# Softmax sums by four 32-column tiles of ones, inverses spread by DMA, norms on ScalarE: one change to a two-attention kernel

## The chip, the cores and the metric

One Trainium2 chip, all eight cores. Each core runs the same program on one of the eight batch elements (1024 tokens of 128 features, float32), and no core talks to another. The metric is the device time of the slowest core in microseconds.

## The reference

Two blocks, each with a LayerNorm ahead of it and one behind it, each added to its input. First a causal attention with 8 heads of 64 and rotary positions:

```python
def _L0_attn_ref(x, Wq, Wk, Wv, Wo):
    q, k, v = ...                       # 8 heads of 64
    q = apply_rope(q); k = apply_rope(k)
    scores = einsum('bhqd,bhkd->bhqk', q, k) * D ** -0.5
    scores = where(causal, scores, -inf)
    attn = einsum('bhqk,bhkd->bhqd', softmax(scores, -1), v)
    return attn.transpose(0, 2, 1, 3).reshape(b, t, H * D) @ Wo.T
```

then an attention of 8 heads of 16 without a mask, whose tokens fall into 4 groups ("experts") of 256. Group e uses only the first 128 / 2^e features of its normalised tokens, and only as many of the output:

```python
for e in range(4):
    xn = _layernorm(x[:, e * n:(e + 1) * n, :], norm_w, norm_b)
    m = d // 2 ** e
    xm = xn[..., :m]
    qs.append(einsum('bnm,dm->bnd', xm, q_w[:, :m]) + q_b)     # k and v the same
...
    out = einsum('bnm,om->bno', attn_out[:, sl, :m], o_w[:m, :m]) + o_b[:m]

x = x + _layernorm(attn1(_layernorm(x)))
x = x + _layernorm(ffn(_layernorm(x)))
```

## The kernel before

The work is cut into named items; each item is a short run of instructions on up to four engines (PATH, lines 222 to 228: P TensorE, A ScalarE, V VectorE, G GpSimd, S the DMA queue of SyncE). A list scheduler in the file (list_schedule, L435) orders the items of every engine before the program is built. It starts, again and again, the item that can start first, and among those that can, the one with the most work behind it. The costs are in TIME (L229), the latencies between engines in LATENCY, and two tables of numbers (PULL, L547, and SLACK) bend the priorities. So the order in each engine's queue comes from tables of numbers. Eight PSUM banks hold results: a ring of six that nearly every item takes one of, and two ("attn") that the second matmul of an attention sums into.

First attention: 8 steps (STEPS), a step being one pair of heads for one half of the queries (512). Steps 0 to 3 are the first half, 4 to 7 the second, which has twice the keys. For each step n:
- rot (L973, L1409), split (L1127, L1430) and stack (L778): queries and keys are projected, rotated, split into a high and a low part of fp32r and put into place by four DMAs each. SyncE issues them.
- max1 (L983, L1436) and top1: scores for the row maxima, reduced on VectorE one block of 128 queries at a time; the maxima go back as an extra row of the queries, by DMA (L832).
- unit1 (L878, L1107, L1246): scores again, minus the maximum, Exp on ScalarE into probs, and on GpSimd the running sum of the blocks of keys into acc.
- pv1 (L897): probs times values, 64 columns of the array a head, into one of the two attn banks. pv1 of step n+2 uses the bank of step n again and waits for scale of step n.
- the softmax sums. sum1 (L1001): 8 matmuls with a tile of acc as the weights (128 columns) and one column of ones moving, so that the sums come out with the queries on partitions; VectorE takes their reciprocals (L1450, 128 x 8). turn1 (L1009) turns them, ScalarE copies (L1177); repeat (L1013) spreads each row over 64 partitions by 8 matmuls with only 8 rows; ScalarE copies the result to ot (L1232), and scale (L1451) multiplies the attn bank by it. Each float32 matmul is two instructions in the trace.

Then oproj (L1022), and between the blocks the chain oproj, stats, norm, x1, stats, norm, xnT for each half of the tokens. stats (L1360) is a few short VectorE instructions; GpSimd raises the variance to -1/2 (L1302); norm (L1381) is four VectorE instructions of 128 x 128 that subtract the mean and multiply by rstd. resid (L1526, L1162) does the same normalisation with another epsilon on ScalarE, with a bias nmr = -mean * rstd that VectorE works out.

Second attention: proj2 (L1032) projects with only the first 128, 64, 32 or 16 rows of features, in two matmuls of 256 tokens, v2p (L1039) in four of 128, with the same rows. The parts go into place by up to 8 DMAs an item (L820). max2 (L1047, L1486), unit2 (L914), pv2 (L927: four heads side by side, 32 columns of the array each) run in five blocks (half of the queries, half of the keys, group of heads). finish: o2T, aoT, resid, fproj, stats f, norm f, add, store. The second half of the queries of the second attention has only 6 strips.

The lines on the sums, in job of TensorE:

```python
for h in range(2):
    for t in range(HT):
        last = mm(m[:, HT * h + t:HT * h + t + 1], acc[:, n % 2, h, t * P:(t + 1) * P], ones[:, 0:1],
                  start=True, stop=True)
```

## Time and profile before

| | us |
|---|---|
| median of 3 runs | 343.98 (342.31 to 345.4) |
| the profiled execution, its own time | 342.69 |
| its span, slowest core (core 4) | 341.2 |
| spans of the eight cores | 330.5 to 341.2 |

The span runs from a core's first instruction to its last. The profile is of core 4: 6075 instructions. Busy time of TensorE is modelled for matmuls that overlap, so 100% busy does not say that the array runs at its peak. PEclk is the clock that was granted to TensorE: 1.0 is 2.4 GHz, 0.5 is 1.2 GHz. In the chain of waits a row is: start in us, length in us, what. PE is TensorE, ACT ScalarE, DVE VectorE, POOL GpSimd, SPq the queue in which SyncE issues DMAs.

### The profile page before, as it was taken

The numbers are of one execution on the slowest core, as the hardware profiler recorded it, in microseconds if no ns is written. First come the engines' busy times: TensorE is split into PE (matmuls) and PEld (weight loads), VectorE is DVE, ScalarE is ACT, GpSimd is POOL, SyncE is SP. The second block draws the span as 40 slices with busy tenths as digits, with TensorE's granted clock in tenths as the row PEclk, the third lists the DMA queues.
The fourth block names the chain that finished last, engine by engine and source line by source line (L and its number), as shares of the span: only waits on it lengthen the run. The fifth ranks groups of instructions, "written<-read, shape, count | busy, mean of one in ns | idle before, by whom it ended". The sixth has DMA issues, their size and how long they took to land.

```text
span 341.2 us, 6075 instructions; the slowest of 8 cores (330.5 to 341.2 us)
## 1 busy us (share of the span) xinstructions
PE 295.4 (87%) x1594; PEld 188.5 (55%) x1594; DVE 178.8 (52%) x389; ACT 122.6 (36%) x235; POOL 123.8 (36%) x146
## 2 busy tenths in 40 slices
PE   0478679999999999989989999999997799699860
PEld 0366566867676755755555644645772473345440
DVE  6673846565577452147863347223445216867154
ACT  1325114331432224233342334353136742077730
POOL 5232326671536158846830048568003000000011
PEclk9989959989899789978995579999679757899995
DMA  5918684807040120304042330000000032000002
GB/s 137 290 26 192 153 190 111 182 14 177 2 92 4 38 57 0 75 19 92 4 94 53 74 84 9 2 1 4 2 0 2 10 77 63 2 0 2 1 2 62
DMA packets 14611, 20.49 MB, mean 60 GB/s; under 512 B 3068, under 2 KB 6834, under 8 KB 14578
## 3 DMA queue, kind: packets, MB, share of 16 engines
q1 hardware_dynamic: 14578, 20.10, 25.2%
q8 instruction: 15, 0.25, 0.3%
q14 instruction: 18, 0.15, 0.1%
HBM read 3.81 MB, written 0.52 MB: 13 GB/s over the span
## 4 chain that ended last, share of the span: by engine, by line
PE 70%; DVE 9%; DMA 7%; issue 5%; SPq 3%; ACT 3%; POOL 2%; DVEq 0%; POOLq 0%; ACTq 0%
PE attn L909 10%; PE ring L993 8%; PE ring L891 8%; PE ring L981 6%; PE ring L892 5%; PE ring L1019 5%; PE attn L942 5%; PE ring L1007 4%; PE ring L1055 4%; PE ring L1037 4%; DMA steps<-hilo 4%; PE ring L922 3%; DMA mask<-mask_in_dram 3%; DVE mx L1486 2%; PE ring L1027 2%
## 5 line engine op out<-in xcount | busy, mean ns | idle before, releaser
L1124 ACT ACTIVATE probs<-ring 128x512 f32<-128x512 f32 (+1 forms) x140 | 76.7, 574 | 103.5 <-PE ring L894 49.6
L1268 POOL TENSOR_TENSOR probs<-probs 128x256 f32<-128x256 f32 (+2 forms) x64 | 58.2, 917 | 15.5 <-ACT probs L1124 12.6
L1441 DVE TENSOR_REDUCE mx<-ring 128x1 f32<-128x512 f32 x64 | 37.0, 588 | 34.9 <-PE ring L993 17.3
L1486 DVE TENSOR_REDUCE mx<-ring 128x1 fp32r<-128x512 f32 x60 | 38.4, 685 | 26.4 <-PE ring L1055 26.1
L1302 POOL TENSOR_TENSOR rstd<-var,neghalf 128x4 f32<-128x4 f32 (+1 forms) x8 | 9.4, 1172 | 95.3 <-DVE var L1377 95.3
L909 PE MATMUL attn<-probs,v 128*64 128x512 f32 (+3 forms) x192 | 41.6, 526 | 1.1 <-ACT probs L1124 1.1
L1281 POOL TENSOR_TENSOR rqk<-rtmp 128x256 f32<-128x256 f32 x32 | 24.1, 757 | 46.8 <-DVE rtmp L1419 41.8
L1261 POOL TENSOR_TENSOR probs<-probs 128x384 f32<-128x384 f32 (+1 forms) x16 | 18.4, 1151 | 43.5 <-ACT probs L1124 33.0
L993 PE MATMUL ring<-k,steps 128*128 128x512 f32 (+2 forms) x64 | 29.0, 471 | 5.6 <-DMA steps<-hilo 5.5
L891 PE MATMUL ring<-steps,k 128*128 128x512 f32 (+2 forms) x64 | 29.8, 466 | 0.0
L1419 DVE TENSOR_TENSOR rtmp<-ring,rope 128x512 f32<-128x512 f32 x32 | 21.8, 688 | 10.8 <-PE ring L981 7.8
L892 PE MATMUL ring<-steps,k 128*128 128x512 f32 (+2 forms) x64 | 25.2, 394 | 0.0
L942 PE MATMUL attn<-probs,v 128*32 128x256 f32 (+1 forms) x176 | 20.1, 518 | 5.0 <-ACT probs L1124 4.5
L981 PE MATMUL ring<-y0t,qs 128*128 128x256 f32 x64 | 22.0, 344 | 0.0
L993 PEld LDWEIGHTS ring<-k,steps 128*128 128x128 f32 x64 | 14.2, 222 | 13.9 <-issue 13.5
L1441 DVE TENSOR_REDUCE m<-ring 128x1 f32<-128x128 f32 (+3 forms) x32 | 14.8, 485 | 13.1 <-PE ring L996 13.0
L981 PE MATMUL ring<-y0t,wqk_lo 128*128 128x256 f32 x64 | 19.9, 311 | 0.0
L981 PE MATMUL ring<-qs 128*128 128x256 f32 x64 | 19.9, 310 | 0.0
L891 PEld LDWEIGHTS ring<-steps,k 128*128 128x128 f32 x64 | 14.0, 219 | 8.2 <-issue 7.9
L1019 PE MATMUL ring<-rrow,ident 8*64 8x128 f32 x128 | 16.5, 330 | 0.0
L996 PE MATMUL ring<-identb,maskt 128*128 128x128 bf16 x64 | 16.1, 251 | 0.0
L909 PEld LDWEIGHTS attn<-probs,v 128*64 128x64 f32 x192 | 10.6, 138 | 9.9 <-issue 7.3
(129 smaller groups left out, 497.7 us busy)
## 6 DMA issues: line engine op xcount, KB each, us to landing
steps<-hilo SPq DMA_DIRECT2D x24, 256.0 KB, 3.9
steps<-hilo SPq DMA_DIRECT2D x24, 128.0 KB, 3.6
k<-hilo SPq DMA_DIRECT2D x8, 256.0 KB, 3.7
rope<-rope_in_dram SPq DMA_DIRECT2D x2, 512.0 KB, 9.0
k<-hilo SPq DMA_DIRECT2D x8, 128.0 KB, 3.7
k<-hilo SPq DMA_DIRECT2D x16, 64.0 KB, 2.0
steps<-hilo SPq DMA_DIRECT2D x16, 64.0 KB, 2.0
ot<-wqk_dram SPq DMA_DIRECT2D x1, 768.0 KB, 11.0
```

Source lines behind the costliest of these rows:

```text
L891: mm(d, kx[:, 0, key], q[:, 0, m0:], start=True, stop=False)
L892: last = mm(d, kx[:, 1, key], q[:, 1, m0:], start=False, stop=True)
L909: last = mm(O[n % 2][D1 * h:D1 * h + D1, q0:], v1[:, kb, (2 * p + h) * D1:(2 * p + h + 1) * D1], probs[:, SLOT_OF[u], c0:c0 + HALF - q0], ...
L942: return mm(O[k % 2][32 * row:32 * row + 32, 0:columns], v2[:, kb, h, :], probs[:, SLOT_OF[UNIT_AT[own + (u,)]], c0:c0 + columns], start=f ...
L981: last = mm(m[:, part * HALF // 2:(part + 1) * HALF // 2], ws[:, p, "qk".index(w), part, :], y[:, t0:t0 + HALF // 2], start=(k3 == 0), sto ...
L993: last = mm(m[:, 0:multiplied], qq[:, n % NQ, h, 0, qb * P:(qb + 1) * P], keys(n, h, b)[:, 0, 0:multiplied], start=True, stop=True)
L1019: last = mm(m[D1 * h:D1 * h + D1, t * P:(t + 1) * P], ident[0:2 * HT, row:row + 1].to_broadcast([2 * HT, D1]), rrow[:, n % 2, :], start=Tr ...
L1124: nc.scalar.activation(probs[:, SLOT_OF[u], c0:c1], bank_of(item)[:, c0:c1], ACT.Exp, scale=SCALE1 if item[0] == "unit1" else SCALE2).then ...
L1268: add(a[:, q0:], a[:, q0:], probs[:, SLOT_OF[u], c0:c0 + HALF - q0], ALU.add).then_inc(sum_done, 1)
L1281: add(rqk[:, k % 2, cols], t[:, 0, :], t[:, 1, :], ALU.add).then_inc(rope_done, 1)
L1441: last = V.tensor_reduce(dst[:, HT * h + qb:HT * h + qb + 1], m[:, 0:w], AX_X, ALU.max)
L1486: last = V.tensor_reduce(mx2[:, a, b, strip:strip + 1], m[:, :], AX_X, ALU.max)
```

## The change

1. Sums. sum1 is now four matmuls: the weights are the 128 x 32 tile of ones, and 256 columns of acc move; each goes to another 32 columns of the array (two heads, two quarters of the queries), and the sum stands on 32 partitions at once. VectorE takes the reciprocal of 128 x 256 into a new buffer, inverse. turn1 and repeat are gone, with their two copies on ScalarE. In their place is spread, 8 DMAs of 32 x 256 from inverse into ot, issued by SyncE; scale waits for them.
2. Norms. Every norm runs on ScalarE as four ACTIVATE with scale rstd and bias nmr, and nmr is worked out on GpSimd, by a second instruction behind the power. VectorE's normalise and the VectorE part of resid are gone. x1 and add now wait for ScalarE.
3. proj2 is one matmul of 512 columns with all 128 rows, v2p four with all 128 rows. xnT scales by live_wb, the norm weights with zeros where a group's features end, in two ACTIVATE of 256 columns instead of one of 512; GpSimd makes live_wb with 8 small instructions in consts.
4. TIME, PULL and SLACK have other numbers, so every queue has another order.

```diff
 def divide(n):
-    return [("sum1", n), ("turn1", n), ("repeat", n), ("scale", n)]
+    return [("sum1", n), ("spread", n), ("scale", n)]
...
-    "split": (0.64, 0.92), "stack": (1.8,), "sum1": (0.88, 0.24), "turn1": (0.24, 0.28), "repeat": (0.94, 0.62),
+    "split": (0.64, 0.92), "stack": (1.8,), "sum1": (0.55, 1.64), "spread": (2.6,),
...
-SLACK, RESERVED = 1.12, 1
+SLACK, RESERVED = 1.43, 1
...
+                if k == "spread":
+
+                    n = item[1]
+                    sp.wait_ge(vec_done, after("vec_done", ("sum1", n)))
+                    if half_of(n):
+                        sp.wait_ge(m_ready, after("m_ready", ("oproj", 0)))
+                    else:
+                        sp.wait_ge(vec_done, after("vec_done", WSPLITS[PAIRS - 1]))
+                    for h in range(2):
+                        for q in range(2):
+                            row = 32 * (2 * h + q)
+                            for to in (D1 * h, D1 * h + 32):
+                                sp.dma_start(ot[to:to + 32, pair_of(n), QUARTER * q:QUARTER * q + QUARTER],
+                                             inverse[row:row + 32, n % 2, :]).then_inc(spread1[n], 16)
...
                     for h in range(2):
-                        for t in range(HT):
-                            last = mm(m[:, HT * h + t:HT * h + t + 1], acc[:, n % 2, h, t * P:(t + 1) * P], ones[:, 0:1],
-                                      start=True, stop=True)
-                if k == "turn1":
...
+                        for q in range(2):
+                            row = 32 * (2 * h + q)
+                            last = mm(m[row:row + 32, 0:QUARTER], ones[:], acc[:, n % 2, h, QUARTER * q:QUARTER * q + QUARTER],
                                       start=True, stop=True, skip_group_check=True)
...
-                    for e in range(2):
-                        wid, t0 = width(HT * c + 2 * e), HALF * c + HALF // 2 * e
-                        last = mm(m[:, e * HALF // 2:(e + 1) * HALF // 2], w2d_sb[0:wid, "qk".index(w), g, :],
-                                  xnt[0:wid, t0:t0 + HALF // 2], start=True, stop=True)
+                    last = mm(m[:, :], w2d_sb[:, "qk".index(w), g, :], xnt[:, half(c)], start=True, stop=True)
...
+                if k in ("norm", "resid"):
+
+                    n, c = ("y", item[1]) if k == "resid" else item[1:]
+                    src, dst = {"x": (x1, ya), "proj": (ya, ya), "y": (x1, ya), "xn": (x1, xn), "f": (ya, ya)}[n]
+                    act.wait_ge(pow_done, after("pow_done", ("stats", stats_for(n), c)))
+                    form = int(n != "y")
                     for t in range(HT * c, HT * c + HT):
...
+                        last = nc.scalar.activation(dst[:, t, :], src[:, t, :], ACT.Identity,
+                                                    scale=rstd[:, form, t:t + 1], bias=nmr[:, form, t:t + 1])
...
+                pool.wait_ge(powered, powers.index(item) + 1)
+                add(nmr[:, which, tiles(c)], less[:, which, tiles(c)], rstd[:, which, tiles(c)], ALU.mult)\
                     .then_inc(pow_done, 1)
...
-                        dve.wait_ge(m_ready, after("m_ready", ("turn1", n - 2)))
-                    last = V.reciprocal(rsum[:, n % 2, :], m[:, 0:2 * HT])
+                        dve.wait_ge(spread1[n - 2], SPREAD1)
+                    last = V.reciprocal(inverse[:, n % 2, :], m[:, 0:QUARTER])
```

Three places in the order. The first is TensorE's queue at the last step of the first attention, before (L1007 is sum1, L1012 turn1, L1019 repeat, L1027 oproj; L1055 is max2, L922 unit2, L1066 top2):

```order
L909 MATMUL attn<-probs,v 64x128 x2
L1055 MATMUL ring<-k,qs 128x512 x2
L1007 MATMUL ring<-ones,probs 128x1 x8
L1066 MATMUL ring<-ident,mx 16x128
L1012 MATMUL ring<-ident,rsum 8x128
L1055 MATMUL ring<-k,qs 128x512 x2
L1019 MATMUL ring<-rrow,ident 64x128 x8
L1055 MATMUL ring<-k,qs 128x512 x3
L922 MATMUL ring<-qs,k 128x512
L1055 MATMUL ring<-k,qs 128x512
L1027 MATMUL ring<-wo_sb,ot 128x128 x16
```

and with the change (L1020 is sum1, L1050 max2, L934 unit2, L954 pv2, L1061 top2):

```order
L1020 MATMUL ring<-probs,ones 32x256 x4
L1050 MATMUL ring<-k,qs 128x512 x2
L934 MATMUL ring<-qs,k 128x512
L1050 MATMUL ring<-k,qs 128x512
L934 MATMUL ring<-qs,k 128x512 x2
L1050 MATMUL ring<-k,qs 128x512
L934 MATMUL ring<-qs,k 128x512
L1050 MATMUL ring<-k,qs 128x512
L934 MATMUL ring<-qs,k 128x512
L1050 MATMUL ring<-k,qs 128x512
L934 MATMUL ring<-qs,k 128x512
L954 MATMUL attn<-probs,v 32x512 x4
```

oproj follows four rows later. Where one unit2 stood ahead of oproj there are now nine, and the first pv2.

The second place is SyncE's queue around the DMAs of the maxima of step 5, before (L794/795 queries, L798/799 keys, L832 maxima):

```order
L794 DMA steps<-hilo 64x2x512
L795 DMA steps<-hilo 64x512
L794 DMA steps<-hilo 64x2x512
L795 DMA steps<-hilo 64x512
L832 DMA steps<-mrow 1x4x128 x2
L798 DMA steps<-hilo 64x1024
```

and with the change (L792/793 queries, L796 keys, L830 maxima, L844 spread):

```order
L844 DMA ot<-inverse 32x256 x8
L792 DMA steps<-hilo 64x2x512
L793 DMA steps<-hilo 64x512
L792 DMA steps<-hilo 64x2x512
L793 DMA steps<-hilo 64x512
L844 DMA ot<-inverse 32x256 x8
L830 DMA steps<-mrow 1x4x128 x2
L796 DMA steps<-hilo 64x1024
```

The eight DMAs of a spread stand ahead of the queries, and again ahead of the maxima, which step 5 needs.

The third place is the end of ScalarE's queue, before (L1160 copies the last attn bank for fproj of the second half):

```order
L1160 COPY v<-attn 128x256
L1124 ACTIVATE probs<-ring 128x512 x5
L1232 COPY rope<-ring 128x512
L1124 ACTIVATE probs<-ring 128x512 x6
L1160 COPY v<-attn 96x256
```

and with the change (L1164 is norm):

```order
L1119 ACTIVATE probs<-ring 128x512 x5
L1220 COPY rope<-ring 128x512
L1119 ACTIVATE probs<-ring 128x512 x6
L1155 COPY v<-attn 96x256
L1164 ACTIVATE ya<-ya,nmr,rstd 128x128 x8
```

Both halves' last norms now stand behind that copy.

## Rows read from the trace of the kernel before

**Rows 1.** The page: TensorE's granted clock in 40 slices, tenths
```profile
PEclk9989959989899789978995579999679757899995
```

**Rows 2.** The page: the chain that ended last, by engine and by line
```profile
PE 70%; DVE 9%; DMA 7%; issue 5%; SPq 3%; ACT 3%; POOL 2%; DVEq 0%; POOLq 0%; ACTq 0%
PE attn L909 10%; PE ring L993 8%; PE ring L891 8%; PE ring L981 6%; PE ring L892 5%; PE ring L1019 5%; PE attn L942 5%; PE ring L1007 4%; PE ring L1055 4%; PE ring L1037 4%; DMA steps<-hilo 4%; PE ring L922 3%; DMA mask<-mask_in_dram 3%; DVE mx L1486 2%; PE ring L1027 2%
```

**Rows 3.** Windows: length, busy PE, PEld, DVE, ACT, POOL, then PEclk, DMA, GB/s
```profile
50.00:120.00 70.00, 70.00 (x451) 49.77 (x450) 41.68 (x78) 21.19 (x43) 33.83 (x50) 0.91 0.36 81
120.00:170.00 50.00, 49.03 (x265) 29.63 (x264) 24.25 (x55) 18.23 (x34) 34.99 (x31) 0.92 0.17 40
170.00:238.80 68.80, 66.90 (x306) 37.46 (x305) 29.80 (x52) 25.49 (x48) 32.61 (x35) 0.85 0.18 40
238.80:282.80 44.00, 39.13 (x186) 25.03 (x187) 16.42 (x48) 20.74 (x40) 3.19 (x4) 0.72 0.08 18
282.80:341.00 58.20, 42.03 (x248) 22.46 (x247) 34.52 (x89) 23.23 (x47) 2.02 (x2) 0.88 0.08 20
```

**Rows 4.** Groups by line: busy us, mean ns of one, idle before
```profile
L1019 PE MATMUL ring<-rrow,ident 8*64 8x128 f32 x128 | 16.5, 330 | 0.0
...
L1007 PE MATMUL ring<-ones,probs 128*128 128x1 f32 x128 | 15.4, 250 | 0.0
...
L1012 PE MATMUL ring<-ident,rsum 128*8 128x128 f32 x16 | 3.7, 322 | 0.3 <-DVE rsum L1450 0.3
```

**Rows 5.** The chain of waits: start us, us, what
```profile
91.62 1.50 PE ring L1019 x16
...
115.81 2.81 PE ring L1019 x16
...
238.81 1.93 PE ring L1007 x16
...
247.64 0.70 DVE ot L1456
...
267.29 1.10 PE ring L1037 x4
...
285.69 0.57 PE attn L942 x8
...
330.44 1.14 PE ring L1084 x8
```

**Rows 6.** Windows around a sum1 and its repeat; columns as in rows 3
```profile
112.00:115.00 3.00, 3.00 (x22) 2.52 (x23) 1.25 (x3) 0.87 (x2) 0.72 (x1) 0.97 0.01 3
...
116.00:121.00 5.00, 5.00 (x25) 4.38 (x25) 1.33 (x3) 1.76 (x3) 0.00 (x0) 0.50 0.64 138
...
180.00:200.00 20.00, 20.00 (x57) 11.06 (x56) 6.71 (x12) 6.06 (x11) 0.86 (x1) 0.50 0.33 74
```

**Rows 7.** All cores: span and mean granted clock of core 0 and core 4
```profile
core 0: 330.5 us, clock 0.919
...
core 4: 341.2 us, clock 0.868
```

**Rows 8.** VectorE's reciprocals L1450 and L1521: ns min/median/max, first and last start
```profile
L1450 DVE RECIPROCAL rsum<-ring x8: 207/207/208, 65.8 to 241.0; 128x8 f32<-128x8 f32 x8
...
L1521 DVE RECIPROCAL rz<-joined x2: 204/229/254, 315.0 to 320.2; 128x16 f32<-128x16 f32 x1, 128x8 f32<-128x8 f32 x1
```

**Rows 9.** SyncE's DMAs of 32 rows: issue ns; KB and us to landing
```profile
L820 SPq DMA_DIRECT2D qs<-hilo x20: 507/591/595, 187.6 to 278.4; - x20
...
qs<-hilo SPq DMA_DIRECT2D x10, 32.0 KB, 1.8
```

**Rows 10.** A norm's instruction on ScalarE and on VectorE, a small one of GpSimd: ns
```profile
L1167 ACT ACTIVATE ya<-x,nmr,rstd x8: 477/478/493, 172.1 to 265.4; 128x128 f32<-128x128 f32 x8
...
L1384 DVE TENSOR_SCALAR ya<-ya,mean,rstd x16: 335/342/1358, 156.6 to 337.3; 128x128 f32<-128x128 f32 x16
...
L1312 POOL TENSOR_SCALAR lowbias<-b2d_sb,parts x1: 293/293/293, 64.8 to 64.8; 128x2 f32<-128x2 f32 x1
```

125 lines of the change are left out of this document (46 added, 79 removed), and 49 rows, old and new, of tables (PATH, PULL).

## The prediction

> **What bounds the kernel now.** I read the cores first, then the chain that ended last, then windows by stretch, the groups by line, and last the single rows in which the change has its parts. The chain of waits is 70% TensorE [rows 2], and in it stand the very lines that the change takes away: repeat (L1019, 5%), sum1 (L1007, 4%) and proj2 (L1037, 4%). By windows [rows 3] TensorE is busy for 185.9 of the 188.8 us from 50 to 238.8 us, with VectorE at 95.7 us, ScalarE at 64.9 and GpSimd at 101.4. So in these 188.8 us, the first attention, TensorE is the bound, and a microsecond of matmul that goes there shortens the kernel if its neighbours can follow. From 238.8 on it is not: TensorE still shows 39.1 of 44.0 us, yet at a mean clock of 0.72; what lies there is a chain from the last sum1 over scale, oproj, two norms, proj2 and its DMAs to the next scores. The last 58.2 us are scores reduced on VectorE, Exp on ScalarE, and a tail on neither array nor clock.
>
> The second thing to see is the clock. PEclk is below 1 in slice after slice [rows 1]. The granted clock has two levels, 2.4 and 1.2 GHz, so a mean of 0.91 over 70 us is 0.09 x 2 x 70 = 12.6 us at the low one; the three stretches of the first attention [rows 3] give 12.6 + 8.0 + 20.6 = 41.2 us. What ran before the clock fell: from 112 to 115 us a sum1 (the clock is 0.97 there, with 22 matmuls in 3 us), and from 116 on it is 0.50, with the engine 100% busy throughout [rows 6]; from 180 to 200 us, behind another sum1 and with proj2, v2p and repeat in it, it is 0.50 for all 20 us. These are matmuls that move one column, or have 8 to 64 of 128 rows. The change takes out all of these kinds.
>
> The Trainium skill, "TensorE: Matmul & The Clock Gate" (Why this matters for your kernels), names gaps between bursts, in which TensorE is idle, as what brings the lower clock. By that rule the stretch from 116 us would not be there, since rows 6 show no gap ahead of it; and if gaps alone decided, the change would leave the 41.2 us as they are. That is the first rival below.
>
> **The change, part by part.**
>
> Sums on TensorE. Before, sum1, turn1 and repeat are busy for 15.4 + 3.7 + 16.5 = 35.6 us [rows 4]. The new sum1 is eight instructions (four matmuls, two each) of 32 columns with 256 moving: exactly the shape of a pv2 of 256 columns, which takes 0.57 us at 285.69 [rows 5]; that row also shows that four tiles side by side do overlap. Eight of them are 4.6 us. The difference is 31.0 us, 3.9 a step; of turn1's 0.46 us about half is a tail that other matmuls cover, so 3.6 a step. Seven of the eight steps lie before 238.8 us, on the bound: 25.4 us. The bounds of this term: repeat takes 1.50 us at the full clock and 2.81 at the low one [rows 5], so at the full clock throughout it is some 3 us less, 22; and not more than 7 x 3.9 = 27.
>
> The clock. Of the 41.2 us, 5.6 are two repeats, already counted; 35.6 remain. If they go to the full clock the gain is between nothing (the clock falls for another reason, or the time was latency) and half, 17.8 us. Between these the cores themselves give a price: core 0 has 0.081 x 2 x 330.5 = 53.5 us at the low clock, core 4 has 90.1, and core 0 is 10.7 us shorter [rows 7], 0.29 us for each of 36.6. I take that price: 10.3 us.
>
> VectorE. The reciprocal grows from 128 x 8 to 128 x 256. No such row is there; the nearest are 207 ns for 8 and 254 for 16 elements [rows 8], some 6.2 ns an element, which gives 1.75 us; the least is what scale needs, 0.70 for 512 columns [rows 5], so 0.35. I take 1.75, the reciprocals' own slope, + 1.54 a step, 12 us in all. Away go the norms, 32 instructions of 0.34 us (11 us) [rows 10], 8 of them in the first attention. There VectorE has 95.7 + 7 x 1.54 - 8 x 0.34 = 103.8 us of then some 155. The Trainium skill, "VectorE: DVE Perf Modes" (First, the fixed hardware budget), says that the reciprocal iterates a divide with a repeat count of 8. At its 0.96 GHz that is an estimate of 2.1 us for 256 elements; the rows' 6.2 ns are nearer to six cycles. By the page the eight would be 3 us more on VectorE, and the last one 0.4 us on the path.
>
> SyncE. A spread is 8 issues of 0.59 us, 4.7 us, and the last lands 1.8 us later, by DMAs of the same 32 KB [rows 9]. That is 38 us more in SyncE's queue. A spread waits for its reciprocal, and behind it wait, at step 5, the queries' DMAs and the maxima, which unit1 needs. What hides that: the stacks stand a step or more ahead, and TensorE has max1 of the next step between. If the cover is gone a step loses up to 1.75 + 4.7 = 6.5 us; if all is hidden, 0. I take 0.3 us a step, 2.1 in all, since TensorE's 188.8 us show waits of under 3 us altogether and max1 of the next step is there as now. scale comes later too, but the attn bank it frees is needed only two steps on.
>
> ScalarE and GpSimd. ScalarE loses 16 copies and gains 32 norm instructions of 0.48 us, 15 us, with 64.9 busy of 188.8 us: hidden but where a norm is on a path. GpSimd's product is bounded by 0.1 and 1.0 us; its nearest small instruction is 0.29 us [rows 10], and I take 0.4 with the wait. The 8 of live_wb are 2.3 us at some 65 us, where GpSimd is half idle: nothing, and 2 us if it were on the path. x1 and add wait for ScalarE instead of for nothing, one hop each.
>
> The chain behind the last sum1. Before: from 238.81 to the end of scale, 248.34, are 9.5 us [rows 5]. After: 0.57 + 1.75 + 4.7 + 1.8 + 0.7 = 9.5 and some 0.8 for hops: + 0.8. Nine unit2 stand ahead of oproj now; ScalarE does them inside those 10 us. Two norms: 4 x (0.48 - 0.34) + 0.4 each, + 1.9; xnT in two pieces + 0.2. Against it the clock: 0.28 x 2 x 44 = 24.6 us of this stretch are at the low one [rows 3], in which oproj and two of three proj2 lie; proj2 of 4 is 1.10 us at the full clock [rows 5], at the low one nearly twice that. On the path that is some 3 us. The 12 DMA issues ahead of the next scores stay. Net 0, between - 4 and + 5.
>
> proj2 and v2p move the same 512 columns with all rows: no time of their own, only the clock.
>
> The tail. Both last norms stand behind the last copy. fproj's matmuls end at 331.6 [rows 5], and VectorE took them at once; now it first waits for norm f of the first half (4 x 0.48 behind the copy at some 330.3) and adds (0.7), until 333: + 1.2. Then product and norm of the second half: + 0.4 + 0.55. Together + 2.2.
>
> The start: VectorE has 2.7 us of norms less ahead of the weights' split. - 0.5, between - 2 and + 1.
>
> Sum, on the profiled execution's own time of 342.7 (span 341.2 and 1.5 around it; the median of the runs is 1.3 higher, which I leave inside the range): 342.7 - 25.4 - 10.3 + 2.1 + 0 + 2.2 - 0.5 = 310.8.
>
> **The rivals.**
> 1. The clock does not mend. For it: in these runs the clock also falls where TensorE was waiting, and a kernel with less matmul work has more gaps. Against it: rows 6, a fall with no gap. Then the term of 10.3 is missing: 321.
> 2. VectorE becomes the bound from 50 to 120 us. It has 41.7 us there [rows 3]; with four reciprocals 47.9, in a stretch that should shrink to 52. At over 90% it would hold PSUM banks and stretch these to some 60: + 8 there, 319; with a little of it later on, up to 324. Against it: the norms' and copies' hops are gone, and the order may spread the reciprocals.
> 3. The clock is worth the full half, and nothing new is waited for: 342.7 - 25.4 - 17.8 + 2.2 - 2 = 300. For it: in the first attention TensorE is busy 98% at either clock.
> 4. The other side: SyncE's queue. If stack and maxima wait behind each spread for the reciprocal and 8 issues, 6.5 us a step, seven steps give back 45 us, and the kernel ends at 354. It decides from 31.9 / 7 = 4.6 us a step. Against it: SyncE's queue has 3% of the chain today [rows 2], and of the eight maxima only that of step 5 stands right behind a spread.
>
> **How the numbers follow.** The forecast, 305 to 317 us, has 0.48; rival 1 (317 to 323) 0.18; rival 2 (to 326) 0.1; rival 3 (297 to 305) 0.2; rival 4, in part or in full, 0.04. The range takes in 1, 2 and most of 3: 298 to 327. A measurement of this kernel tells about 1% from no change. Faster by over 1% has 0.94, within 1% 0.03, slower 0.03.
>
> **What would show it.** Right: no PEclk of 0.50 behind a sum1; the stretch from the first unit1 to the last sum1 shorter by some 33 us; sum1 x8 near 0.6 us; a reciprocal of 1.7 to 1.8 us; spread's issues near 4.7 us. Wrong: the clock's low stretches at the same items (rival 1); matmuls that wait for reductions from 50 to 120 us (2); unit1 or max1 waiting for DMAs of the maxima or the stack, with SyncE's queue at spread (4); a longer chain between the last sum1 and the third block's scores than 44 us.

## The result, and the profile after

The changed kernel takes 326.46 us (median of 4 runs, 326.2 to 328.1), where the one before takes 344.42 on the same chip: ratio 0.952, 95% interval 0.948 to 0.956. The forecast was 311, between 305 and 317. So 18 us came where 33 were expected.

The page of the profiled execution (326.43 us, span 324.9 on core 1): busy time by engine, the granted clock in 40 slices [rows 1], and the chain that ended last [rows 2].

```profile
PE 251.7 (77%) x1372; PEld 152.3 (47%) x1372; DVE 178.7 (55%) x355; ACT 128.1 (39%) x253; POOL 127.4 (39%) x162
...
PEclk9995987999799999999968989999689955699995
...
PE 46%; SPq 18%; DVE 12%; DMA 11%; issue 6%; ACT 4%; POOL 1%; DVEq 0%; ACTq 0%; POOLq 0%
SPq L818 7%; PE attn L921 7%; DMA steps<-hilo 6%; PE ring L993 6%; PE ring L1005 5%; PE ring L903 5%; PE attn L954 4%; SPq L844 4%; PE ring L934 3%; PE ring L904 3%; DVE mx L1473 3%; PE ring L1050 3%; DMA mask<-mask_in_dram 3%; PE ring L984 3%; PE ring L1027 2%
```

TensorE had 70% of the chain and has 46%; SyncE's queue had 3% and has 18%, of which 4 are the spreads (L844) and 7 the stacks of the second projections (L818). The windows of the same stages; columns as in [rows 3]:

```profile
50.00:115.00 65.00, 60.23 (x377) 39.82 (x376) 45.69 (x77) 19.66 (x40) 37.05 (x59) 0.95 0.46 104
115.00:150.00 35.00, 31.86 (x183) 17.98 (x182) 19.68 (x35) 11.44 (x22) 23.28 (x22) 1.00 0.24 54
150.00:221.20 71.20, 62.46 (x290) 32.05 (x286) 39.06 (x70) 30.82 (x62) 44.24 (x46) 0.93 0.26 61
221.20:265.50 44.30, 29.33 (x170) 17.54 (x171) 12.74 (x35) 23.38 (x48) 3.58 (x6) 0.87 0.09 22
265.50:324.90 59.40, 42.09 (x227) 22.72 (x226) 32.62 (x82) 25.75 (x54) 2.42 (x4) 0.79 0.08 20
```

Before, TensorE was busy for 185.9 of 188.8 us up to the last sum1; now for 154.6 of 171.2. It has 31 us less to do, and 16.6 us in which it waits. For what, the waits of TensorE from 50 to 221 us show, first of after, then of before (50 to 238.8 us); columns: what waited, for what, us in total, times, longest.

```profile
PE ring L1005 <- DMA steps<-hilo: 8.0, 5, 2.9
PE ring L903 <- ACT rqk L1209: 2.4, 1, 2.4
PE ring L1012 <- DVE m L1431: 1.3, 1, 1.3
PE attn L921 <- DVE ot L1442: 1.1, 1, 1.1
PE attn L921 <- ACT probs L1119: 1.1, 2, 0.8
PE ring L903 <- DMA steps<-mrow: 1.0, 1, 1.0
```

```profile
PE attn L909 <- ACT probs L1124: 1.1, 2, 0.8
PE ring L993 <- DMA steps<-hilo: 1.0, 1, 1.0
PE ring L863 <- DVE xn L1384: 0.4, 1, 0.4
```

Half of the waiting is max1 (L1005) for the stacks of keys and queries: 8.0 us in five waits, none over 2.9. The rest is unit1 (L903) for a bank and for the maxima, the maxima's own matmul (L1012), and pv1 (L921) for scale and for probs, each 1.0 to 2.4 us. No single long wait took the place of the work. The chain of waits at the first spread (start us, us, what):

```profile
65.84 0.61 PE ring L1020 x8
...
67.00 1.77 DVE inverse L1436
68.89 0.57 SPq L844
...
73.21 0.57 SPq L844
...
78.55 1.64 SPq L792
...
80.23 3.15 DMA steps<-hilo
...
83.52 0.63 PE ring L1005
```

Sum 0.61 us, reciprocal 1.77, eight issues to 73.8, then the stacks behind them, and max1 at 83.52.

For the comparison of all runs I divide each execution at three points, read from each core's trace as the median of eight cores: the first sum1, the last sum1, and the first matmul of the maxima of the third block of the second attention (top2 0,1,0). "Waits" is the time between the first and last sum1 in which no matmul runs, "low" the time at the low clock between them. The times are medians, in us; the kernel before took 343.3 to 344.9 beside them. Any of these kernels has some slower executions, in which cores show a lower clock; the ratios leave them out and the times do not (so e3 has 329.3 beside 0.950), and the profiles of e8 and e17 are of such executions, so that their stages are to be read within 1 us.

| kernel | to first sum1 | to last sum1 | to third block | rest | waits | low | time | ratio to before |
|---|---|---|---|---|---|---|---|---|
| before | 63.2 | 173.7 | 56.3 | 46.2 | 2.9 | 37.5 | 344.4 | 1 |
| after | 64.4 | 155.6 | 54.2 | 48.2 | 17.1 | 13.7 | 326.5 | 0.952 |
| e1 no spread, full sums | 65.1 | 155.7 | 52.7 | 48.3 | 15.5 | 6.8 | 328.1 | 0.952 |
| e2 spread from ScalarE | 65.1 | 187.1 | 56.6 | 48.3 | 38.7 | 41.0 | 363.1 | 1.053 |
| e3 masks later | 64.7 | 155.0 | 53.3 | 48.1 | 16.5 | 17.1 | 329.3 | 0.950 |
| e4 queue doubled | 64.8 | 192.7 | 59.7 | 48.0 | 43.4 | 44.4 | 370.3 | 1.076 |
| e5 before, sums cut | 63.3 | 150.9 | 49.8 | 46.2 | 9.9 | 17.1 | 314.3 | 0.915 |
| e6 half sums, no spread | 64.6 | 150.9 | 50.1 | 48.5 | 13.5 | 10.2 | 318.7 | 0.928 |
| e7 reductions added | 64.6 | 162.5 | 53.6 | 48.3 | 20.8 | 20.5 | 334.8 | 0.975 |
| e8 one column again | 64.7 | 165.9 | 55.8 | 48.3 | 12.6 | 22.2 | 341.5 | 0.993 |
| e9 spread by copies | 65.5 | 155.3 | 53.5 | 48.4 | 18.3 | 10.2 | 326.6 | 0.951 |
| e10 partial rows | 65.0 | 156.2 | 53.9 | 48.2 | 16.5 | 10.2 | 328.5 | 0.956 |
| e11 fewer stack DMAs | 64.9 | 151.9 | 49.7 | 48.0 | 12.3 | 13.7 | 317.9 | 0.926 |
| e12 order numbers of before | 70.4 | 151.4 | 56.3 | 48.3 | 19.7 | 17.1 | 333.8 | 0.973 |
| e13 low parts on GpSimd | 66.9 | 156.2 | 53.9 | 48.1 | 16.3 | 18.8 | 329.9 | 0.962 |
| e14 e1 and e13 together | 65.5 | 158.9 | 53.4 | 48.6 | 15.8 | 13.7 | 330.9 | 0.964 |
| e15 queue alone | 64.8 | 153.1 | 49.8 | 48.0 | 15.6 | 11.9 | 320.7 | 0.935 |
| e16 eight rows again | 66.4 | 163.8 | 54.2 | 48.4 | 13.2 | 20.5 | 339.9 | 0.988 |
| e17 queue and wait | 65.0 | 156.0 | 53.0 | 48.0 | 17.3 | 13.7 | 326.9 | 0.950 |
| e18 all shapes again | 64.7 | 182.8 | 59.5 | 48.2 | 9.0 | 37.5 | 364.8 | 1.061 |

The miss stands in one column. The forecast's sum gave the first attention 173.7 - 25.4 - 10.3 + 2.1 = 140.1 us; it takes 155.6. The stretch behind it was forecast unchanged and is 2.1 us shorter, the rest was forecast at + 2.2 and is + 2.0, the start at - 0.5 and is + 1.2.

### The profile page after: what moved, and what is told of

Same layout as the page of the kernel before. It is cut to its first block, busy times and chain, and to the rows that moved or that the text cites. A ratio compares the mean times of both kernels' runs of the same rounds, so it can differ in the third digit from the quotient of the medians.

```text
span 324.9 us, 5653 instructions; the slowest of 8 cores (320.5 to 324.9 us)
## 1 busy us (share of the span) xinstructions
PE 251.7 (77%) x1372; PEld 152.3 (47%) x1372; DVE 178.7 (55%) x355; ACT 128.1 (39%) x253; POOL 127.4 (39%) x162
## 4 chain that ended last, share of the span: by engine, by line
PE 46%; SPq 18%; DVE 12%; DMA 11%; issue 6%; ACT 4%; POOL 1%; DVEq 0%; ACTq 0%; POOLq 0%
SPq L818 7%; PE attn L921 7%; DMA steps<-hilo 6%; PE ring L993 6%; PE ring L1005 5%; PE ring L903 5%; PE attn L954 4%; SPq L844 4%; PE ring L934 3%; PE ring L904 3%; DVE mx L1473 3%; PE ring L1050 3%; DMA mask<-mask_in_dram 3%; PE ring L984 3%; PE ring L1027 2%
## 5 line engine op out<-in xcount | busy, mean ns | idle before, releaser
L1473 DVE TENSOR_REDUCE mx<-ring 128x1 fp32r<-128x512 f32 x60 | 37.7, 684 | 15.8 <-PE ring L1050 15.8
L1427 DVE TENSOR_REDUCE mx<-ring 128x1 f32<-128x512 f32 x64 | 35.8, 582 | 17.7 <-PE ring L1005 13.8
L1269 POOL TENSOR_TENSOR rqk<-rtmp 128x256 f32<-128x256 f32 x32 | 24.8, 780 | 45.7 <-DVE rtmp L1405 43.4
L921 PE MATMUL attn<-probs,v 128*64 128x512 f32 (+3 forms) x192 | 40.7, 516 | 2.4 <-DVE ot L1442 1.1
L1005 PE MATMUL ring<-k,steps 128*128 128x512 f32 (+2 forms) x64 | 29.1, 474 | 11.7 <-DMA steps<-hilo 10.7
L903 PE MATMUL ring<-steps,k 128*128 128x512 f32 (+2 forms) x64 | 27.8, 435 | 3.9 <-ACT rqk L1209 2.4
L904 PE MATMUL ring<-steps,k 128*128 128x512 f32 (+2 forms) x64 | 23.4, 365 | 0.0
L1005 PEld LDWEIGHTS ring<-k,steps 128*128 128x128 f32 x64 | 13.6, 212 | 20.5 <-issue 20.4
L954 PE MATMUL attn<-probs,v 128*32 128x256 f32 (+1 forms) x176 | 17.9, 465 | 6.3 <-ACT probs L1119 5.7
L1050 PE MATMUL ring<-steps,qs 128*128 128x512 f32 x30 | 16.1, 652 | 6.7 <-DMA steps<-hilo 6.0
L903 PEld LDWEIGHTS ring<-steps,k 128*128 128x128 f32 x64 | 12.9, 201 | 12.8 <-issue 12.5
L1129 ACT CAST hilo<-rqk 128x512 fp32r<-128x512 f32 x16 | 9.9, 617 | 22.1 <-POOL rqk L1269 16.0
L993 PEld LDWEIGHTS ring<-y0t,qs 128*128 128x128 f32 x64 | 14.0, 219 | 6.7 <-issue 6.2
```

Source lines behind the costliest of these rows:

```text
L903: mm(d, kx[:, 0, key], q[:, 0, m0:], start=True, stop=False)
L904: last = mm(d, kx[:, 1, key], q[:, 1, m0:], start=False, stop=True)
L921: last = mm(O[n % 2][D1 * h:D1 * h + D1, q0:], v1[:, kb, (2 * p + h) * D1:(2 * p + h + 1) * D1], probs[:, SLOT_OF[u], c0:c0 + HALF - q0], ...
L954: return mm(O[k % 2][32 * row:32 * row + 32, 0:columns], v2[:, kb, h, :], probs[:, SLOT_OF[UNIT_AT[own + (u,)]], c0:c0 + columns], start=f ...
L993: last = mm(m[:, part * HALF // 2:(part + 1) * HALF // 2], ws[:, p, "qk".index(w), part, :], y[:, t0:t0 + HALF // 2], start=(k3 == 0), sto ...
L1005: last = mm(m[:, 0:multiplied], qq[:, n % NQ, h, 0, qb * P:(qb + 1) * P], keys(n, h, b)[:, 0, 0:multiplied], start=True, stop=True)
```

## The experiments

The first four were made from the changed kernel before anything was known of the first attention but the new waits. Theory Q puts the loss on SyncE's queue, V on VectorE, C on the clock and the chains of the rest; S says that VectorE's wait for the masks holds up the start. From e5 on, theory A says that what the change adds eats the gain, and theory F that the rest of the pipeline cannot follow a shorter TensorE. Of each edit the lines that matter are shown, with "..." for arguments and lines left out.

**e1, no spread.** The ones are 64 columns wide, 512 columns move, and the reciprocal of 128 x 512 goes straight into ot. It computes everything.

```diff
-   mm(m[row:row + 32, 0:QUARTER], ones[:], acc[:, n % 2, h, QUARTER * q:QUARTER * q + QUARTER], ...)
+   mm(m[D1 * h:D1 * h + D1, :], ones[:], acc[:, n % 2, h, :], ...)
-   V.reciprocal(inverse[:, n % 2, :], m[:, 0:QUARTER])
+   V.reciprocal(ot[:, pair_of(n), :], m[:, :])
```

> The changed kernel with its queues' orders, but no spread: the tile of ones is 64 columns wide and 512 columns move, so the sums stand on all 128 partitions, and VectorE writes the reciprocal of 128 x 512 (twice as long, some 3.5 us) straight into ot. SyncE loses its 64 DMAs (39 us of issue), TensorE gains 0.4 us a step, VectorE 1.75 us a step. Theory Q (SyncE's queue of DMA issues is what took the gain in the first attention): faster than the changed kernel by 6 to 12 us, 315 to 320, and the stretch from the first to the last sum1 goes from 155 to under 148 us. Theory V (VectorE became the bound): its 14 us more make it slower, 328 to 335. Theory C (the clock): no clear change, 324 to 329.

Measured 328.05 us (326.4 to 331.4), ratio 0.952 (0.945 to 0.959): the same as the changed kernel, with 64 DMAs fewer, and by its number theory C's. But VectorE pays 1.60 us more a step (1758 ns in the changed kernel), and TensorE moves twice the columns:

```profile
L1419 DVE RECIPROCAL ot<-ring x8: 3357/3358/3360, 68.6 to 224.8; 128x512 f32<-128x512 f32 x8
```

Two changes that cancel look like none; e6 takes them apart.

**e2, the same DMAs from ScalarE's queue.**

```diff
-   ORDER["S"]: ("spread", n)        sp.dma_start(ot[...], inverse[...])
+   ORDER["A"]: ("spread", n)        act.dma_start(ot[...], inverse[...])
```

> The changed kernel, but the 8 DMAs of each spread are issued by ScalarE, at the place where the planner has them in time; SyncE's queue has the others in the same order. ScalarE is 39% busy and gains 8 x 4.9 us of issue. Theory Q: the stacks and maxima are on time, but Exp waits some 5 us a step now and then: 316 to 324. Theories V and C: no gain, and ScalarE's stops cost something: 327 to 335.

363.13 us, ratio 1.053 (1.044 to 1.062). Every theory missed. ScalarE waits with its Exp behind the issues, and TensorE behind ScalarE: 14.4 us in 5 waits of pv1 for probs. An issue takes ScalarE's queue 0.61 us, where SyncE's takes 0.58 for the same DMA:

```profile
L1225 ACTq DMA_DIRECT2D ot<-inverse x64: 514/612/1448, 70.2 to 264.1; - x64
```

**e3, the masks' item back behind the weights' split in VectorE's order.**

```diff
+ORDER["V"].remove(("masks",))
+ORDER["V"].insert(ORDER["V"].index(("wsplit", 4)) + 1, ("masks",))
```

> The changed kernel with one item moved in VectorE's queue: masks (it waits for the mask's DMA, which lands at 16.85 us) from ahead of y0T of the first half to behind the split of the weights, where nothing needs it yet. Theory S (this wait holds up the start): the first sum1, at 65.8 us, comes 2 to 3 us earlier, and the whole is 1.5 to 3 us shorter, 323.5 to 325. If the start is bound by other things (the weights' DMA, the stack's): 326 to 327.

329.34 us, ratio 0.950 (0.940 to 0.959); the first sum1 is at 64.7 instead of 64.4 us. The masks' place does nothing; S fell.

**e4, the queue doubled.** Behind each spread DMA a second one of 32 x 4 into a spare tile, for which scale waits too.

```diff
+   sp.dma_start(spare[to:to + 32, n % 2, q, :], inverse[row:row + 32, n % 2, 0:4]).then_inc(spread1[n], 16)
```

> The changed kernel with 8 more DMAs in each spread, of 32 x 4 into a spare tile: 64 more issues on SyncE, 39 us, and hardly any bytes. Theory Q: nearly every one of them is on the path: slower by 20 to 39 us, 346 to 365. Theories V and C: SyncE's queue has room, slower by 0 to 8 us, 327 to 334.

370.29 us, ratio 1.076 (1.069 to 1.083): + 44 us for 64 issues of 0.6 us (39 us). Q had the direction and, with 346 to 365, too little; V and C are far off. The run lengthens two things at once, the queue and the time until scale may start, so the 44 us are not the price of the queue alone. Nor do they say what the first 64 issues cost; e15 shows that it is far less.

**e5, the kernel before with its sums cut.** Before's own order and waits; on TensorE sum1 is one matmul and repeat one in bfloat16. Left out: the values of the sums.

```diff
-   8 x mm(m[:, HT * h + t:HT * h + t + 1], acc[...], ones[:, 0:1], ...)
+   mm(m[:, 0:2 * HT], acc[:, n % 2, 0, 0:P], ones[:, 0:2 * HT], ...)
-   8 x mm(m[D1 * h:D1 * h + D1, t * P:(t + 1) * P], ident[0:2 * HT, row:row + 1].to_broadcast([2 * HT, D1]), rrow[:, n % 2, :], ...)
+   mm(m[:, :], maskt[:], identb[:, 0:1].to_broadcast([P, HALF]), ...)
```

> The kernel before, in its own order, with next to no work on TensorE for the sums: sum1 is one matmul of 8 columns instead of eight of one column, repeat one matmul of 512 columns in bfloat16 instead of eight of 8 rows; all hops, copies and waits stay, nothing is added to VectorE or SyncE (left out: the sums' values). It takes some 3.5 us a step from TensorE, as the change does. Theory A (what the change adds, on VectorE and in SyncE's queue, eats the missing 14 us): with none of it added the first attention shortens by the forecast's 33 us or nearly, first sum1 to last sum1 141 to 146 us, TensorE's waits there under 6 us, total 308 to 315 us. Theory F (the rest of the pipeline cannot follow a shorter TensorE: scores wait for the keys and queries, which wait for rotation, split and stack): first sum1 to last 152 to 160 us, waits of TensorE there 12 to 18 us, total 322 to 330 us. For the clock: with these matmuls gone, less than 20 us at the low clock between the sums (37.5 before) if it was their shape or place that lowered it.

314.3 us, ratio 0.915 (0.912 to 0.918). This is the run that the rest hangs on. Nothing was added to any engine, TensorE's busy time between the sums fell from 170.7 to 140.6 us, by 30.1, and the stretch fell by 22.8 only. Its waits there, from 65 to 216 us of the slowest core:

```profile
PE ring L993 <- DMA steps<-hilo: 4.5, 4, 1.3
PE ring L891 <- ACT rqk L1206: 3.6, 1, 3.6
PE ring L863 <- DVE xn L1376: 1.7, 1, 1.7
PE attn L909 <- ACT probs L1116: 1.4, 3, 0.8
```

Of A's and F's numbers neither fits: the total is A's (308 to 315), the first attention lies between (151; A said 141 to 146, F 152 to 160), and so do the waits (9.9 us; A said under 6, F 12 to 18). Both are at work. The low clock went from 37.5 to 17.1 us, under the 20 that stood for the sums' matmuls as its cause. The third stretch, 49.8 us, is 6.5 shorter than before.

**e6, half sums.** e1 with the sums and the reciprocal of the first 256 tokens only, so TensorE and VectorE carry what they do in the changed kernel (left out: the other inverses).

```diff
-   V.reciprocal(ot[:, pair_of(n), :], m[:, :])
+   V.reciprocal(ot[:, pair_of(n), 0:QUARTER], m[:, 0:QUARTER])
```

> The changed kernel without the 64 spreads: TensorE's sums on 64-column tiles for the first 256 of 512 tokens (0.6 us), reciprocal of those 256 straight into its place (1.77 us), so that TensorE and VectorE carry what they do in the changed kernel, and SyncE's queue 38 us less (left out: the inverses of half the tokens). Theory A with SyncE's queue as its cause: first sum1 to last 140 to 147 us, total 310 to 318 us, TensorE waiting for stacks under 3 us in all. Theory A with VectorE as its cause, or theory F: 324 to 329 us, waits for stacks 6 us and more as in the changed kernel (8.0) and in the run with full sums and no spread (6.7).

318.7 us, ratio 0.928 (0.926 to 0.931). So the spread costs the changed kernel 7.8 us in the medians; by the stages it is 4.7 in the first attention and 4.1 behind the last sum1. And what e1 has beyond e6, the longer reciprocal and the longer sum together, costs as much, 4.8 and 2.6 us. Yet the waits for stacks are still there:

```profile
PE ring L990 <- DMA steps<-hilo: 5.7, 5, 2.2
```

**e7, VectorE's price.** Four reductions of 128 x 256 more, ahead of each reciprocal.

> The changed kernel with four more reductions of 128x256 on VectorE ahead of each reciprocal, about as much again as a reciprocal or somewhat over (no output depends on them). If VectorE's load is what holds the first attention back, most of what is added comes out: + 8 to 16 us, 334 to 343. If SyncE's queue, they delay each spread by the same, so some of it comes out too, + 4 to 8. If the pipeline of keys and queries alone (theory F), 0 to + 4: 326 to 331.

```profile
L1438 DVE TENSOR_REDUCE spare<-ring x32: 411/414/425, 65.8 to 231.1; 128x1 f32<-128x256 f32 x32
```

334.81 us, ratio 0.975 (0.972 to 0.978). 32 x 0.414 = 13.2 us were added, 8.4 came out: 0.63 us for each, in V's range, though VectorE is busy for 55% of the span. They stand between the sum and its reciprocal, so they also put off spread and scale by 1.66 us a step; how much of the price is load and how much this chain, the run doesn't say.

**e8, one column again; e16, eight rows again.** The old shapes back ahead of each new sum, into spare columns of its bank.

```diff
+   8 x mm(m[:, QUARTER + HT * h + t:...], acc[:, n % 2, h, t * P:(t + 1) * P], ones[:, 0:1], ...)        (e8)
+   8 x mm(m[D1 * h:D1 * h + D1, ...], ident[0:2 * HT, row:row + 1].to_broadcast([2 * HT, D1]), ident[0:2 * HT, :], ...)        (e16)
```

> The changed kernel with the eight matmuls of one moving column per step of before put back ahead of the new sums, into spare columns (no output depends on them). Price of TensorE's time and the clock by shape. If such matmuls bring the low clock, low time between the sums goes from 14 to 30 us or more and falls stand behind each sum1; total + 10 to 20 us. If the clock follows TensorE's waits, low time stays at 10 to 18 us; the time rises by what TensorE's 1.9 us a step cost while it waits elsewhere anyway: + 4 to 13 us.

> The changed kernel with eight matmuls of 8 rows and 128 moving columns (repeat's shape) put back ahead of the new sums of each step, into spare columns, from the identity, so that they wait for nothing (no output depends on them). They take 1.5 us a step at the full clock. If few rows bring the lower clock, low time between the sums goes from 14 to 30 us or more, and the total is 340 to 350; if not, low time stays at 10 to 20 us and the total at 334 to 341.

341.5 us (ratio 0.993, 0.989 to 0.996) and 339.9 us (0.988, 0.981 to 0.996). The low clock goes from 13.7 to 22.2 and 20.5 us: between what the two theories said in e8, at the edge of "no" in e16. Either shape alone brings back less than half of the 23.8 us by which the low clock had shrunk.

**e9, copies in place of DMAs.** Eight ScalarE copies of 32 x 256, two at a time between Exp; computes all.

```diff
-   sp.dma_start(ot[to:to + 32, ...], inverse[row:row + 32, n % 2, :])
+   nc.scalar.copy(ot[to:to + 32, ...], inverse[row:row + 32, n % 2, :])
```

> The changed kernel with each spread as eight copies of 32x256 on ScalarE, two at a time between its Exp, in place of eight DMAs of SyncE; computes all. Theory Q (SyncE's queue costs some 8 us in the changed kernel, as the run with half sums showed: 318.7 against 326.5): ScalarE has 62 of 171 us busy in the first attention, takes 3 us more a step, and scale comes after some 4 us instead of 6.5: total 318 to 323 us, the chain from the last sum1 to the third block's scores near 50 us as with half sums. Rival: Exp are held up behind copies that wait for the reciprocal, as when ScalarE issued the DMAs (363): 328 to 340 us, TensorE waiting for probs.

326.62 us, ratio 0.951 (0.948 to 0.954), though SyncE's queue is 38 us lighter: 64 copies of 0.40 us. It lies between Q's 318 to 323 and the rival's 328 to 340. By itself it doesn't kill Q, since the copies put 26 us on ScalarE (pv1 waits for probs for 2.0 us instead of 1.1); e15 does that. What the copies share with the DMAs is that scale comes late; VectorE stood before it for 4.8 us, and for 5.9 us in the changed kernel (63 to 225 us; here the copies', then the changed kernel's row).

```profile
DVE ot L1450 <- ACT ot L1149: 4.8, 4, 2.0
```

```profile
DVE ot L1442 <- DMA ot<-inverse: 5.9, 4, 2.5
```

**e10, partial rows.** proj2 and v2p in pieces of 16 to 128 rows, as before.

```diff
-   mm(m[:, :], w2d_sb[:, "qk".index(w), g, :], xnt[:, half(c)], ...)
+   2 x mm(m[:, ...], w2d_sb[0:wid, "qk".index(w), g, :], xnt[0:wid, t0:t0 + HALF // 2], ...)
```

> The changed kernel with proj2 and v2p on 8 to 128 rows as before (two matmuls of 256 columns each, widths by expert). If partial rows bring the lower clock, the low clock between the sums rises from 14 to 25 us or more and the time by 3 to 6 us (330 to 333). If the clock follows TensorE's waits: low clock 10 to 18 us, time 325 to 329.

328.5 us, ratio 0.956 (0.953 to 0.959), low clock 10.2 us. The third part of the change, alone, does nothing to the clock; what it is worth, 0 to 2 us, is within the intervals.

**e11, fewer stack DMAs.** e6 with the low rows of later stacks left out.

```diff
+   if not cut(n, w):        (queries from step 3, keys from step 6)
        sp.dma_start(dst[D1:P, 0, :], src[rows, ...]).then_inc(done, 16)
```

> The kernel of the run with half sums (no spreads; 318.7 us) with, besides, only two of four DMAs in the stacks of queries from step 3 on and of keys from step 6 on (left out: the low rows of these stacks, and half of the inverses). Theory F says that what is left of TensorE's waits in the first attention (14.4 us where 2.9 were before) is the way from split over SyncE's four issues and their landing to the next max1: first sum1 to last 144 to 148 us instead of 150.9, waits for stacks under 3 us instead of 5.7, total 312 to 316. If other waits take their place: 150 to 152 us, total 317 to 320.

317.85 us against 318.7, ratio 0.926 (0.923 to 0.928): the same. The waits for stacks went, and others came (50 to 225 us, the first and the last of seven rows):

```profile
PE ring L893 <- DMA steps<-mrow: 2.2, 1, 2.2
...
PE ring L995 <- DMA steps<-hilo: 1.1, 2, 0.7
```

So F's narrow form (the stacks are why) fell, and its wider form (the pipeline cannot follow) is what is left.

**e12, the pulls and slack of before** in the changed kernel.

> The changed kernel with the pulls and slack of before, so that the planner places the new items by the old numbers. If the new order is part of the gain, the time is 332 to 350 us, with TensorE's waits in the first attention above 22 us. If it is worth nothing: 324 to 329.

333.82 us, ratio 0.973 (0.970 to 0.976). The new order is worth 7.4 us, but not where I looked for it (TensorE's waits are 19.7 us, not over 22): the first sum1 comes 6 us later, the first attention is 4.2 shorter (151.4), the third stretch 2.1 longer.

**e13 and e14, low parts on GpSimd,** with spreads and (e14) without.

```diff
-   V.tensor_tensor(hilo[:, s, 1, :], rqk[:, s, :], hilo[:, s, 0, :].bitcast(F32), ALU.subtract)
+   nc.gpsimd.tensor_tensor(hilo[:, s, 1, :], rqk[:, s, :], hilo[:, s, 0, :].bitcast(F32), ALU.subtract)
```

> The changed kernel with the subtraction that makes the low part of keys and queries (split, 16 of 128x512, 0.69 us each on VectorE) on GpSimd, at the places that the plan gives it; computes all. VectorE has 10 us less in the first attention. Theory V (VectorE's time is what the first attention now pays for, about 0.6 us for each us, as 328.1 against 318.7 and 334.8 against 326.5 suggest): 317 to 322 us. Rival: the subtraction takes 1.3 us on GpSimd, behind sums of Exp, and keys and queries come later: 327 to 336 us with more waits for stacks.

> The run with full 64-column sums and no spread (328.1 us), with the low parts on GpSimd as well; computes all. VectorE then has what it has in the changed kernel, and SyncE's queue 38 us less. If VectorE's 1.6 us a step were what took away the gain of the missing spreads: 317 to 323 us, and a kernel that beats the changed one. Rival as before, GpSimd late: 328 to 336.

329.87 and 330.92 us (0.962, 0.957 to 0.967; 0.964, 0.959 to 0.969): some 1% slower than without the move. A subtraction takes 1.29 us on GpSimd where VectorE takes 0.68:

```profile
L1342 POOL TENSOR_TENSOR hilo<-rqk,hilo x16: 1262/1288/1304, 27.8 to 159.2; 128x512 fp32r<-128x512 f32 x16
```

In e13 the first sum1 comes 2.5 us later, and the first attention, with 11 us less on VectorE, is no shorter (156.2 against 155.6). The waits for stacks did not grow as the rival had it, 5.4 us against 7.8 in the changed kernel (medians of the cores). Theory V in the form "time on VectorE is what counts" doesn't stand. No version here that computes everything beats the changed kernel.

**e15, the queue alone; e17, the queue and the wait.** e6 with eight small DMAs at spread's place; in e17 scale waits for them.

```diff
+   for e in range(8):
+       sp.dma_start(spare[16 * e:16 * e + 16, 4 * n:4 * n + 4], ones[16 * e:16 * e + 16, 0:4]).then_inc(spread1[n], 16)
+   dve.wait_ge(spread1[n], SPREAD1)        (ahead of scale, e17 alone)
```

> The kernel with half sums and no spread (318.7 us) with eight small DMAs (16 rows of 16 bytes) per step at spread's place in SyncE's queue, which wait for the reciprocal as spread does but for which nobody waits. It prices the queue without the later scale and without the 256 KB. Theory Q: most of the 8 us comes back, 323 to 327 us, first sum1 to last 154 to 157. If what costs is that scale comes 5 us later: 318 to 321.

> The run with the queue alone (320.65 us), in which scale now also waits until all eight small DMAs have landed; only their bytes differ from the changed kernel's. Spread's 7.8 us would then be 2.0 for the queue, and the rest for the later scale: if so, 325 to 328 us, first sum1 to last 155 to 157, last sum1 to the third block's scores near 54 (49.8 without the wait). If the 256 KB of each spread, beside the stacks' transfers, cost as well: 322 to 324, and the second part up at 54 while the first stays near 153.

320.65 us (0.935, 0.932 to 0.939) and 326.88 us (0.950, 0.943 to 0.957). The queue is 2.0 us of the spread's price and the later scale 6.2 (2.4 and 5.0 by the ratios, whose interval is 5 us wide for e17); the bytes add nothing that shows. Q's 323 to 327 for e15 missed; its rival, 318 to 321, fits, and so do e17's 325 to 328. In the first attention they make 2.2 and 2.9 us, behind the last sum1 0 and 3.2 (49.8, then 53.0).

**e18, all three shapes again.**

> The changed kernel with all three shapes back that it took away: eight one-column matmuls and eight of 8 rows ahead of each sum, and proj2 and v2p on part of the rows. If together they are what lowered the clock in the kernel before (37.5 us low between the sums), low time is 32 us or more and the total 355 to 365. If their shares only add up (13.7, + 8.5, + 6.8, + 0), 25 to 31 us, 350 to 356. If the clock follows something else, 10 to 22 us.

364.75 us, ratio 1.061 (1.050 to 1.073). The low clock between the sums is 37.5 us, what it was before, with TensorE waiting for 9.0 us; the total is in the range for "together". Its line of the page has the falls inside the first attention again:

```profile
PEclk9999889879899878999967989899678955599985
```

A rival stands untested: the old shapes also bring work (TensorE is busy between the sums for 174.2 us instead of 138.7), and no run added as much work in full shapes. Against it, the changed kernel has long busy stretches at the full clock (columns as in [rows 3]):

```profile
87.10:110.00 22.90, 22.51 (x144) 14.41 (x144) 16.92 (x29) 7.62 (x15) 14.09 (x20) 1.00 0.35 82
```

## Why the prediction was wrong

**TensorE's work and the clock: right in kind, 3.7 us short.** Between the first and the last sum1 TensorE is busy for 138.7 us instead of 170.7 (medians over the cores, like the waits), 32.0 less; forecast were 25.4 + 10.3 = 35.7. The new sum1 takes 0.61 us, as forecast. The issues of the spread, and the reciprocal:

```profile
L844 SPq DMA_DIRECT2D ot<-inverse x64: 517/575/1294, 68.9 to 228.3; - x64
L1436 DVE RECIPROCAL inverse<-ring x8: 1757/1758/1759, 67.0 to 222.2; 128x256 f32<-128x256 f32 x8
```

The 1.75 us that the slope of the reciprocals gave [rows 8] was 1.76. By the Trainium skill, "VectorE: DVE Perf Modes" (First, the fixed hardware budget), the estimate was 2.1; the measurement decides: (3358 - 1758) / 256 = 6.25 ns an element, the slope of the rows again.

The clock was mended, though not to the end: 23.8 us of the 37.5 at the low level between the sums went, which at the forecast's own price of 0.29 is 6.9 us instead of 10.3. Rival 1 fell with that, and e18 shows it from the other side: with all shapes back the 37.5 us are back. That these matmuls together bring it is shown; whether by their shape or by the work that they are is not (e18), nor that each has a fixed share, since alone they brought 8.5, 6.8 and none (or less), and together 23.8. What is left of the low clock on core 1 follows waits: from 83.7 us, when the wait for a stack had ended at 83.52, from 165.6, within one that ended at 166.7, and from 186.1, behind the 2.4 us of unit1 for a bank. The Trainium skill, "TensorE: Matmul & The Clock Gate" (Why this matters for your kernels), names idle gaps; for these three falls the trace agrees, for the 37.5 us of before and of e18 (2.9 and 9.0 us of waits) it doesn't.

**The step that failed: "I take 0.3 us a step, 2.1 in all, since TensorE's 188.8 us show waits of under 3 us altogether".** The prediction said that a microsecond of matmul shortens the kernel "if its neighbours can follow", gave that condition no price, and let all 35.7 us come through but for 2.1. TensorE's waits between the sums went from 2.9 to 17.1 us, + 14.2 instead of + 2.1. Small waits of before said only that TensorE was late for everyone; they didn't say how early the others were. The runs take the 15.5 us missing in the first attention (155.6 against 140.1) apart so:

- 12.9 us are there with the spreads taken out: 150.9 us in e6, against the 138.0 of a forecast without its 2.1 for the queue. Of these 10.6 are new waits of TensorE (13.5 instead of 2.9), and some 2 are TensorE's own, whose busy time fell by 33.5 instead of 35.7. Nor do they come from what the change adds, since e5 adds nothing and takes 150.9 us too: of 30.1 us taken from TensorE 22.8 came through, 76%. e5, e6 and e11 have TensorE busy for 140.6, 137.2 and 139.3 us and different waits, and take 150.9, 150.9 and 151.9.
- 2.6 us are what the spread costs beyond its 2.1: 4.7 in all. SyncE's queue as such is 2.2 of that (e15), the term as it was forecast; some 2.9 come when scale waits for the DMAs (e17).

The prediction dismissed that wait: "scale comes later too, but the attn bank it frees is needed only two steps on". Both halves are off. Against the kernel before, scale does not come later: from the start of its sum to its own start are 10.8 us on the mean of the steps and cores, where before had 15.2; it comes later than the 9.3 us that e6 has without spreads. And two steps are not always enough: pv1 waits for scale once, where in e15 it hardly does (first e15's row, then e17's, 50 to 225 us).

```profile
PE attn L912 <- DVE ot L1431: 0.2, 1, 0.2
```

```profile
PE attn L912 <- DVE ot L1432: 1.0, 1, 1.0
```

That accounts for 0.8 of the 2.9 us. Another candidate is what stands behind scale in VectorE's order: VectorE waits before scale for the 5.9 us shown with e9. The traces don't bear it out. TensorE's waits for reductions are no longer in e17 than in e15 (0.9 us for mx in both, 1.2 against 1.6 for m), and in e5, with its 150.9 us, VectorE stands before scale for much longer (63 to 225 us):

```profile
DVE ot L1448 <- ACT ot L1224: 13.8, 4, 5.1
```

So what carries the rest of the 2.9 us stays open.

The other place with a price for the late scale is the last step, where oproj needs its result and nothing is left to hide it; there it was booked. The timeline from the last sum1 (start us, us, engine, line; idle before in brackets):

```profile
221.25 0.64 PE L1020 MATMUL ring<-probs,ones 128*32 128x256 f32 x8 [0.23 <-POOL probs L1256]
...
222.16 1.76 DVE L1436 RECIPROCAL inverse<-ring 128x256 f32<-128x256 f32 x1 [0.34 <-PE ring L1020]
...
224.05 4.86 SPq L844 DMA_DIRECT2D ot<-inverse  x8
...
230.70 0.69 DVE L1442 TENSOR_TENSOR ot<-attn,ot 128x512 f32<-128x512 f32 x1 [3.26 <-DMA ot<-inverse]
231.51 4.76 PEld L1027 LDWEIGHTS ring<-wo_sb,ot 128*128 128x128 f32 x22 [3.21 <-issue]
231.54 4.82 PE L1027 MATMUL ring<-wo_sb,ot 128*128 128x128 f32 x21 [2.80 <-DVE ot L1442]
```

From 221.25 to 231.39 are 10.1 us; the forecast had 9.5 + 0.8. The stretch came to - 2.1 instead of 0: the spread's 4.1 us (54.2 against 50.1 in e6) are in it, and against them 6.2 us of gains (56.3 to 50.1). The sums and the clock alone bring 6.5 there, in e5.

**Tail and start.** The tail's + 2.2 measured + 2.0. VectorE takes fproj's last matmul 1.24 us behind its end instead of 0.23 (+ 1.0, forecast + 1.2), and from the end of the last power to the end of the add are 2.9 us instead of 2.2 (+ 0.7, forecast 0.95). The product on GpSimd is 0.20 us, at the low end of 0.1 to 1.0:

```profile
318.32 1.01 POOL L1292 TENSOR_TENSOR rstd<-var,neghalf 128x4 f32<-128x4 f32 x1 [6.43 <-DVE var L1374]
319.47 0.20 POOL L1295 TENSOR_TENSOR nmr<-less,rstd 128x4 f32<-128x4 f32 x1
319.76 1.65 ACT L1164 ACTIVATE ya<-ya,nmr,rstd 128x128 f32<-128x128 f32 x4 [5.92 <-POOL nmr L1295]
321.51 0.69 DVE L1546 TENSOR_TENSOR x<-x,ya 128x512 f32<-128x512 f32 x1 [3.34 <-ACT ya L1164]
```

The start was forecast at - 0.5 and is + 1.2; the masks' place is not why (e3), and what is stays open.

**The rivals.** Rival 2 came nearest in the total, 319 to 324 and up to 326, and that is luck: VectorE is busy for 45.7 us of the 65 from 50 to 115 us, far from the 90% it named, and TensorE's waits for reductions are 0.9 and 1.3 us. What holds of it is that a microsecond more on VectorE, ahead of the reciprocal, costs 0.63 (e7). Rival 3 asked that nothing new be waited for, and fell with the 17.1 us. Rival 4 named a cost that is there, SyncE's queue at the spreads, and missed its size: the queue is 2.0 us and the whole spread 7.8, not 45. With twice the issues (e4) the kernel is 26 us slower than before.

**What stays open.** What sets the 151 us below which the first attention didn't go. It isn't TensorE's work, the spread, or the stacks' DMAs alone; the runs suggest several chains of the same length (rotation, split, stack, max1; Exp, sums; reductions and banks), and that is argued, not shown. Nor is it known what carries most of the 2.9 us that scale's wait costs there. Putting scale later in VectorE's order wasn't tried by itself; with the order numbers of before (e12) scale comes 13.0 us behind its sum instead of 10.8, and the first attention is 4.2 us shorter, but other items moved as well. Whether full-shape matmuls of the same amount would lower the clock too was not tried. The price of the low clock by itself was not measured.
